# A grouped convolution with its weights held in the array, in two half-width tiles, and y turned inside SBUF by VectorE

### What does this kernel compute?

```python
# layer 0: grouped convolution along the 512 positions, 9 taps, 4 groups of 8 channels
out = lax.conv_general_dilated(x, weight, (1,), [(4, 4)],
                               dimension_numbers=('NCH', 'OIH', 'NCH'), feature_group_count=4)
y = out + (c @ c_weight.T)[:, :, None] + bias[None, :, None]
x = x + ffn(y)                       # D = 512: base = y @ W_base.T + b_base
                                     # top 2 of 8 experts, LoRA of rank 16 each
# layer 1: each sample has its own 32 x 32 matrix over the channels
z = einsum('boi,bih->boh', agg_w, x) + agg_b[:, :, None]
x = x + ffn(z)
```

### Which lines change?

- The convolution swaps its operands. The weights of a group, 128 rows by 64 columns for 8 output positions by 8 channels, are stationary, and the data move. x is laid out in HBM as two windows of 16 positions that start 8 positions apart, so that one window holds all that 8 outputs need. A tile takes 8 matmuls (4 groups by 2 windows) of 128 x 64 stationary and 128 moving columns; window 0 writes PSUM rows 0 to 63, window 1 rows 64 to 127.
- In the loop the convolutions of three tiles run together in every third step, each into a PSUM bank of its own. x has three buffers, and a tile of it is 512 KB where it was 384 KB.
- The result has (position, channel) in the partitions. VectorE adds the bias and then turns each 32 x 32 block with its transpose, from y0 into y_raw (three buffers). The scratch tensor for y is gone, as are the stores and loads of it, the 16 small copies that moved tile 0, and the way of the bias through HBM.
- The bias of the convolution for all tiles is made by four matmuls in the opening.
- In a step, turn_hw of layer 1 stands before the mixing product, and b_product of layer 1 before the second product of layer 0. ScalarE and VectorE have a few operations in another order.

```diff
+            def convolve(slot, out):
+                for g in range(GROUPS):
+                    for window in range(WINDOWS):
+                        rows = slice(window * REACH * CG, (window + 1) * REACH * CG)
+                        last = mm(out[rows, :].rearrange("p (n g b) -> p n g b", g=GROUPS, b=NB)[:, :, g, :], conv_w[:, g, :],
+                                  x_win[slot][:, g * WINDOWS + window, :].rearrange("p (n b) -> p n b", b=NB),
+                                  start=True, stop=True, skip_group_check=True)
+                        if g == GROUPS - 1:
+                            last.then_inc(s["conv"], 1)
...
-                for g in range(GROUPS):
-                    mm(ps_conv[:, g * P:(g + 1) * P], x[:, g, :], conv_w[:, g, :], start=(g == 0), stop=False,
-                       skip_group_check=True)
-
-                for pair in range(PAIRS):
-                    out = ps_conv[:, 2 * pair * P:2 * (pair + 1) * P].rearrange("p (g x) -> p g x", g=2)
-                    last = mm(out[:, :, P // 2:], x[:, GROUPS + pair, :],
-                              conv_w[:, GROUPS + pair, :].rearrange("p (g x) -> p g x", g=2),
-                              start=False, stop=True, skip_group_check=True)
-                last.then_inc(s["conv"], 1)
...
+            def conv_three(t):
+                pe.wait_ge(s["y0"], t)
...
+                pe.wait_ge(x_loaded, 16 * (t - LOOP_FROM + 1))
+                for n in range(UNROLL):
+                    convolve((LOOP_FROM + 2 + n) % UNROLL, ps_conv[n])
...
-            def step(t, has):
+            def step(t, slot, has):
                 first_product(0, t)
+                if has(-2):
+                    turn_hw(1, t - 2)
                 mix_product(t - 1)
                 if has(-2):
-                    turn_hw(1, t - 2)
+                    b_product(1, t - 2)
                 second_product(0, t)
-                if has(-2):
-                    b_product(1, t - 2)
-                if has(2):
+                if isinstance(t, int) and t == 2:
                     conv(t + 2)
+                elif has(2) and slot == 0:
+                    conv_three(t + 2)
                 first_product(1, t - 1, before_low=lambda: turn_hw(0, t))
                 b_product(0, t)
                 second_product(1, t - 1)
...
+            def conv_out(t, slot, out=ps_conv[0]):
+                dve.wait_ge(s["conv"], 2 * (t + 1))
...
+                v.tensor_tensor(y0[:, :].rearrange("p (c b) -> p c b", b=NB), out[:, :].rearrange("p (c b) -> p c b", b=NB),
+                                the_bias.unsqueeze(2).to_broadcast([P, SPT * GROUPS, NB]), ALU.add).then_inc(s["y0"], 1)
+                dve.wait_ge(s["y0"], t + 1)
+                need(dve, s["yl"][0], t - UNROLL)
+                v.transpose(y_raw[slot][:, :, :].rearrange("p k (c o) -> p c k o", o=CG),
+                            y0[:, :].rearrange("p (c b) -> p c b", b=NB)).then_inc(s["yt"], 1)
...
-            def step(t, has):
+            def step(t, slot, has):
                 choose(0, t)
                 if has(-2):
                     turned_hw(1, t - 2)
-                turned1(t - 1)
+                gate(0, t)
                 if has(-2):
                     result(t - 2)
-                gate(0, t)
+                turned1(t - 1)
                 if has(2):
-                    conv_out(t + 2)
+                    conv_out(t + 2, (slot + 2) % UNROLL, ps_conv[0 if isinstance(t, int) and t < LOOP_FROM else slot])
```

More of the change, by code:

```diff
@@ L70 @@
 UNROLL = 3
[L71 to L74, removed]
+ROUNDS = (TILES - 2 - LOOP_FROM) // UNROLL - 1
+assert LOOP_FROM + (ROUNDS + 1) * UNROLL == TILES - 2 and LOOP_FROM % UNROLL == 0
 LINKS = [4, 5]
@@ L81 @@
 WEIGHED = slice(EQUAL.stop, EQUAL.stop + 2 * E)
-PACK = {"condT": N, "cw": C, "W0": P, "W1": P, "W2": E, "side": C, "b0": 1, "b1": 1,
+PACK = {"condT": N, "cw": C, "W0": P, "W1": P, "W2": E, "side": GROUPS, "b0": 1, "b1": 1,
         "b2": E, "ident": P, "iota": E, "own": SPT * E}
@@ L132, in build @@
         column_sums = sb("column_sums", [P, AR + D])
-        x_first = sb("x_first", [P, XCOLS, P])
-        x_raw = sb("x_raw", [P, XCOLS, P])
+        x_win = [sb(f"x_win{n}", [P, XWIN, P]) for n in range(UNROLL)]
         x_tok = sb("x_tok", [P, D])
         xb = sb("xb", [P, D])
-        y0_first = sb("y0_first", [P, D])
         y0 = sb("y0", [P, D])
-        y_first = sb("y_first", [P, KT, P])
-        y_raw = sb("y_raw", [P, D])
+        y_raw = [sb(f"y_raw{n}", [P, KT, P]) for n in range(UNROLL)]
         x1 = sb("x1", [P, D])
@@ L199, in need, with stages @@
             eng.wait_ge(semaphore, value)
-        def stages(eng, step, last_step=None):
+        def stages(eng, step):
             def at(t):
-                (step if t < LAST - 1 else last_step or step)(t, lambda k: 0 <= t + k < TILES)
+                step(t, t % UNROLL, lambda k: 0 <= t + k < TILES)
             for t in range(2, LOOP_FROM):
@@ L211, in stages @@
                 t = i * UNROLL + LOOP_FROM
-                for j in range(UNROLL):
-                    step(t + j, lambda k: True)
-            at(LAST - 1)
+                for slot in range(UNROLL):
+                    step(t + slot, slot, lambda k: True)
+            for t in range(LOOP_FROM + ROUNDS * UNROLL, LAST):
+                at(t)
         def turned(y, t):
-            return ps_hwT[1] if isinstance(t, int) and t in (0, LAST) else ps_hwT[y]
+            return ps_hwT[2] if isinstance(t, int) and t in (0, LAST) else ps_hwT[y]
         def out_banks(y, t):
@@ L346, in step @@
                     store(t - 2)
-                if has(2):
-                    store_y(t + 2)
-                    load_y(t + 2)
+                if has(5):
+                    load_x(t + 5, (slot + 5) % UNROLL)
             load_tok(2)
-            store_y(3)
-            load_y(3)
+            for t in range(LOOP_FROM + 2, LOOP_FROM + 4):
+                load_x(t, t % UNROLL)
             stages(sp, step)
@@ L367, in conv @@
             def conv(t):
-                if isinstance(t, int) and t == 0:
+                if t == 0:
                     pe.wait_ge(l_conv, 16)
                 need(pe, s["y0"], t)
[L371 to L376, removed]
@@ L386, in conv @@
-                last.then_inc(s["conv"], 1)
+                pe.wait_ge(x_opening[t], 16)
+                convolve(t % UNROLL, ps_conv[0])
+            def conv_three(t):
+                pe.wait_ge(s["y0"], t)
+                if isinstance(t, int) and t == LOOP_FROM + 2:
+                    pe.wait_ge(sums_ready, 2)
+                pe.wait_ge(x_loaded, 16 * (t - LOOP_FROM + 1))
+                for n in range(UNROLL):
+                    convolve((LOOP_FROM + 2 + n) % UNROLL, ps_conv[n])
@@ L475, in mix_product @@
                 for k in range(KT):
[L476 removed]
+                    last = mm(ps_mix[:, k * P:(k + 1) * P], x1[:, k * P:(k + 1) * P], mixing(t), start=True, stop=True)
                 last.then_inc(s["mix"], 1)
@@ L542, in _ @@
             turn_probabilities()
-            pe.wait_ge(cond_more, 3)
-            for n in range(1, 4):
-                biases_product(n, some_cond[:, n, :]).then_inc(cb_mm, 1)
             conv(1)
@@ L565, in _ @@
             second_product(1, 0)
-            def last_step(t, has):
-                first_product(0, t)
-                turn_hw(1, t - 2)
-                mix_product(t - 1)
-                b_product(1, t - 2)
-                second_product(0, t)
-                first_product(1, t - 1, before_low=lambda: turn_hw(0, t))
-                b_product(0, t)
-                second_product(1, t - 1)
-            stages(pe, step, last_step)
+            stages(pe, step)
             first_product(0, LAST)
@@ L664, in turned1, with step @@
                 copy(features(1, t, HI)[:, :, :], mixed()).then_inc(s["yh"][1], 1)
-            def step(t, has):
+            def step(t, slot, has):
                 if has(-2):
                     turned_hw(1, t - 2)
+                weigh(0, t)
                 turned1(t - 1)
-                weigh(0, t)
-                high_y(t + 1)
+                high_y(t + 1, (slot + 1) % UNROLL)
                 turned_hw(0, t)
@@ L942, in step @@
                 gate(1, t - 1)
-            biases(0, 1)
+            biases()
             scores()
             probabilities()
-            first_conv_out()
+            conv_out(0, 0)
             turned_probabilities()
-            dve.wait_ge(s["y0"], 1)
-            for n in range(SPT):
-                move_first(2, n)
-            move_first(3, 2)
-            move_first(3, 3)
-            biases(1, 3)
-            conv_out(1)
+            conv_out(1, 1)
             low_wa_part(0, FIRST_KS, 1)
@@ L1025, in form_x1b, with step @@
                 g.tensor_tensor(dst[:, :], x1[:, :], base_bias[:, :], ALU.add).then_inc(s["x1b"], 1)
-            def step(t, has):
+            def step(t, slot, has):
                 form_base_bias(t - 1)
```

(30 more changed lines are left out.)

235 lines of the change are left out of this document (72 added, 163 removed).

### What did one profiled run look like?

How to read it: one execution, slowest core, us unless ns; L and a number is a source line. 1 busy time by engine, 2 the same in 40 slices (tenths; PEclk the granted TensorE clock), 3 DMA queues, 4 the chain that set the end, 5 groups by cost and what they waited for, 6 DMA issues and landing times.

```text
span 378.4 us, 8431 instructions
## 1 busy us (share of the span) xinstructions
PE 369.4 (98%) x2649; PEld 361.5 (96%) x2649; DVE 206.8 (55%) x834; ACT 125.2 (33%) x372; POOL 174.7 (46%) x144
## 2 busy tenths in 40 slices
PE   8969999999999999999999999999999999999996
PEld 7659999999999999999999999999999999999995
DVE  3638655555455555545555554555555455555545
ACT  2543432233233223323322332333233233323331
POOL 5329644534553453455345345534544553454550
PEclk9989999999999999999999999999999999999999
DMA  8936745333444433343443334344334434433101
GB/s 275 395 108 202 188 126 147 133 114 124 140 129 133 152 126 113 122 140 129 132 147 130 113 123 141 130 131 146 131 113 122 141 130 130 146 131 111 56 29 56
DMA packets 41051, 51.91 MB, mean 137 GB/s; under 512 B 7184, under 2 KB 23344, under 8 KB 41040
## 3 DMA queue, kind: packets, MB, share of 16 engines
q1 hardware_dynamic: 40368, 51.26, 42.4%
q10 hardware_dynamic: 672, 0.52, 0.5%
HBM read 34.70 MB, written 17.06 MB: 137 GB/s over the span
## 4 chain that ended last, share of the span: by engine, by line
PE 88%; POOL 4%; DMA 3%; issue 2%; DVE 1%; ACT 0%; DVEq 0%; POOLq 0%
PE ps_out L425 34%; PE ps_out L439 23%; PE ps_out L462 12%; PE ps_mix L476 7%; PE ps_conv L378 7%; PE ps_conv L383 3%; DMA y_scratch<-y 2%; POOL yT L1007 1%; PE ps_out L483 1%; PE ps_t L448 1%; POOL xb L1013 1%; PE ps_out L448 1%; DMA y_raw<-y_scratch 1%; POOL base_bias L1070 1%; POOL k_sums L1062 1%
## 5 line engine op out<-in xcount | busy, mean ns | idle before, releaser
L425 PE MATMUL ps_out<-wa,yT 128*128 128x392 f32 x756 | 152.0, 348 | 0.0
L425 PEld LDWEIGHTS ps_out<-wa,yT 128*128 128x128 f32 x756 | 130.5, 189 | 1.4
L439 PE MATMUL ps_out<-wb,yT 128*128 128x256 f32 x756 | 103.1, 286 | 0.0
L439 PEld LDWEIGHTS ps_out<-wb,yT 128*128 128x128 f32 x756 | 94.4, 189 | 0.0
L1007 POOL TENSOR_TENSOR yT<-y_raw,yT 128x512 fp32r<-128x512 f32 x31 | 40.0, 1292 | 92.9 <-ACT yT L598 92.9
L1018 POOL TENSOR_TENSOR base_bias<-passed,bias 128x512 f32<-128x512 f32 x31 | 40.0, 1291 | 91.1 <-ACT passed L649 91.1
L462 PE MATMUL ps_out<-lb_w,hwT 128*128 128x256 f32 x384 | 57.1, 284 | 4.3 <-ACT hwT L598 4.0
L462 PEld LDWEIGHTS ps_out<-lb_w,hwT 128*128 128x128 f32 x384 | 52.2, 189 | 5.2 <-issue 4.0
L1013 POOL TENSOR_TENSOR xb<-x_tok,bias 128x512 f32<-128x512 f32 x32 | 42.3, 1320 | 2.2 <-DMA bias<-in_bias 2.2
L598 ACT ACTIVATE hwT<-ps_t 128x128 fp32r<-128x128 f32 x34 | 9.5, 278 | 98.8 <-PE ps_t L448 98.8
L833 DVE MAX8 top<-ps_out 128x8 f32<-128x8 f32 x64 | 10.9, 170 | 51.5 <-issue 50.2
(11 more groups left out here) (101 smaller groups left out, 338.2 us busy)
## 6 DMA issues: line engine op xcount, KB each, us to landing
x_raw<-in_x_phase SPq DMA_DIRECT2D x30, 384.0 KB, 3.4
x_tok<-in_x_tok SPq DMA_DIRECT2D x32, 256.0 KB, 2.6
out<-res SPq DMA_DIRECT2D x31, 256.0 KB, 2.0
y_scratch<-y SPq DMA_DIRECT2D x30, 256.0 KB, 2.2
y_raw<-y_scratch SPq DMA_DIRECT2D x30, 256.0 KB, 2.7
wa_raw<-in_wa SPq DMA_DIRECT2D x2, 784.0 KB, 8.8
wb_raw<-in_wb SPq DMA_DIRECT2D x2, 512.0 KB, 8.1
x_first<-in_x_phase SPq DMA_DIRECT2D x2, 384.0 KB, 5.7
```

The costliest lines, as they stand in the source:

```text
L425: last = mm(out_banks(y, t)[:, 0, 0:AR + DH], features(y, t, dp)[:, k, :], wa[y][:, wp, k, :], start=(n == 0 and k == 0), stop=(n == len(S ...
L439: last = mm(out_banks(y, t)[:, 1, OUT], features(y, t, dp)[:, k, :], wb[y][:, wp, k, :], start=(n == 0 and k == 0), stop=False, skip_group ...
```

### How long did it take before?

| | value |
|---|---|
| time, median of 3 | 380.01 us |
| time of the profiled execution | 380.2 us |
| its span | 378.4 us |
| PE busy | 369.4 us (98%) |
| DVE busy | 206.8 us (55%) |
| ACT busy | 125.2 us (33%) |
| POOL busy | 174.7 us (46%) |
| mean granted TensorE clock | 0.995 of full speed |
| moved by DMA | 51.91 MB |

### Did it help?

Faster: a run takes 2.8% less time than it did.

The changed kernel takes 369.01 us (median of 4 runs, 367.09 to 369.34) against 379.87 us: a ratio of 0.972, 95% interval 0.967 to 0.978; a fifth run, which the median leaves out, took 372.04 us. Unaltered and run again beside three of the experiments (the windows in blocks, one tile in every step, the old order) it took 369.67 us against 379.6 (0.975, interval 0.972 to 0.977). The other experiments ran on other chips beside the kernel before alone, whose medians there were 379.03 to 379.69 us.

The account below looks back on a forecast made before the run. TensorE, busy for 98% of the span, was taken to bound the kernel where the change acts. The terms summed as 380 - 7 - 4 + 2 = 371 us, with 370 predicted as likeliest and a range of 362 to 382.

Parts of the forecast that it names:

- The half-width matmuls run side by side: Convolution on TensorE: two windows writing different halves of PSUM rows overlap, so four pairs take 0.89 us a tile.
- The danger that I named: Convolution: half-width matmuls run one after another, 1.78 us a tile, 391 us in all; chance of slower 0.16.
- 7 us in the loop: Loop convolutions: three tiles together take 3.0 us against 3.75; about 29 tiles save 0.25 us each.
- 4 us in the opening: Opening: TensorE's 3.65 us idle behind y's store and 0.42 us wait for tile 0's copies go, less weight-load delays.
- one more in the likeliest case: Opening: it shortens by more than its one wait, making 370 us likeliest instead of the sum of 371.
- the weight loads might hold something back: Opening: the 4 us gain is less whatever the weight loads then hold back; no size given.
- VectorE has room for the turn: VectorE: a 128x512 transpose per tile near 0.69 us, 0.8 with the wait, fits its idle time.
- 2 us for the new order of a step: Steps: layer 1's hwT is needed sooner while VectorE still chooses experts, costing 0.05 to 0.1 us a step.

Follow-up runs that it names:

- the windows in blocks: Changed kernel with the convolution's four matmuls of window 0 first, then the four of window 1: 376.08 us, ratio 0.992 to the kernel before.
- one tile in every step: Changed kernel with the loop's convolutions made one tile in every step instead of three in every third: 372.59 us, ratio 0.983 to the kernel before.
- the old order: Changed kernel with each step's operations ordered as in the kernel before, still three tiles in every third step: 388.34 us, ratio 1.025 to the kernel before.

### Why was the prediction right?

370 us was predicted and 369.0 measured. The main cause that was forecast, half-width matmuls that run side by side, is the one that the runs show; that the total fits to 1 us is in part luck, since errors of the terms cancel. The terms one by one:

**The half-width matmuls run side by side: right, and it decides the outcome.** I took eight half-width matmuls at the price of four full ones, 0.89 us a tile, and 3.0 us for three tiles with the switches, against 3.75 before. Three tiles take 2.77 us in the trace, and 2.85 with what the product ahead of them loses; a pair of records starts every 109 ns, 0.87 us a tile. With both windows sent to the same half of the PSUM rows, all else alike, three tiles took 5.39 us and the kernel 393.4 us. So the main cause of the gain is that two matmuls with 64 stationary columns, writing different halves of the PSUM rows, work at the same time. The danger that I named, serial matmuls with 391 us, has about that size; it does not happen.

**7 us in the loop: 8 us.** A step fell from 11.03 to 10.74 us, 27 times. I had 3.75 us for three tiles before and 3.0 after, 0.25 us a tile; the steps show 3.75 and 2.89. A step without a convolution takes 9.78 us, with a group of three tiles 12.67 and with a single tile 10.92, and so the switch in and out of the half-width tiles costs 0.26 us, near the 0.3 that I had allowed, and a tile 0.875 us, near the 0.89. Of the 0.29 us a step, 0.12 come from the new matmuls at one tile a step (374.5 us with the step's products in their old order), and 0.17 from making three tiles together. By my own terms it would have been 0.06 and 0.19: batching is the larger part, as the prediction implied without saying so.

**4 us in the opening, and one more in the likeliest case: 3.3 us.** ScalarE's wait of 5.2 us for the store of y and TensorE's 3.65 us behind it went, and the first product of tile 0 starts 2.2 us earlier (1.5 in another trace of the same kernel). But 2.2 us of new idle time stand before the first product of tile 1: VectorE makes the low part of the second weights (2.31 us) before the residual that TensorE needs. I had subtracted nothing for it, though I wrote that the weight loads might hold something back; it was the splitting of the weights on VectorE, not the loads. With the residual put first that wait was gone and the kernel took 368.0 us. About half of the 2.31 us is VectorE waiting in its turn: the same instruction takes 1.21 to 1.22 us in five other traces where GpSimd does nothing beside it. Issuing the load of y later in the old kernel, which takes ScalarE's wait out of the way, gave nothing clear (378.7 against 379.4 us), for a wait of 3.45 us then stood ahead of the next product: the trip through HBM was the bound.

**VectorE has room for the turn: right.** It takes 0.71 us a tile; I had 0.69. With the turn made twice, the loop was 0.1 us slower over 27 steps, and the opening 0.4 us.

**2 us for the new order of a step: wrong, it costs nothing to speak of.** I feared that TensorE would wait for hwT of layer 1. No wait for it is in the loop; the order costs 0.01 us a step (10.92 against 10.91 us, one tile a step in either order). What I had not seen is what it is for: with the old order and three tiles in every third step, TensorE waits 0.88 us for VectorE to read the bank that it is about to overwrite, in 19 steps, and the kernel takes 388.3 us, more than before the change. In the old kernel the convolution in every step had covered that read. By itself the new order gives nothing (381.2 us in the old kernel, none of the loss in the loop).

The errors, 1 us too little in the loop, 1 us or more too much in the opening and 2 us for a cost that is not there, cancel to 1 us, and that is luck. How the gain splits within the opening, between the copies of tile 0, the trip of y and the way of the bias through HBM, was not separated.

### What carries over to other kernels?

In this kernel a matmul with half of the stationary columns costs a full one, and is worth using only where another for the other half stands near it in the stream; then a pair costs one. Collect such work, because the change in and out costs 0.26 us each time. When work is collected from every step into every third, ask what it had covered in the steps that it leaves: a read of a PSUM bank that was hidden by 1.25 us of convolution turned into 0.88 us of waiting, until the order of the step was changed with it.

### What did the runs show of the hardware that was not expected?

- Half-width matmuls need not alternate. In blocks of four for one half and four for the other, 48 records took 3.48 us, against 2.77 alternating and 5.39 all in one half: so work for the other half is found some records ahead. The first record of a block started right behind the fifth of the eight before it, three records ahead of its place in the program. Whether it can be more was not tested. Matmul records thus started out of program order.
- Going to half-width tiles and back costs 0.26 us between fp32r products, by the lengths of the steps with no, one and three tiles (9.78, 10.92 and 12.67 us). Behind an fp32 product the entry costs 0.18 us instead of 0.08.
- VectorE's turn of 128x512 fp32 in blocks of 32x32, written with strides, takes 712 ns, about as much as an addition of that size (684 to 692).
- A subtraction of 128x1024 on VectorE, with both inputs in SBUF, takes 1.21 to 1.22 us where GpSimd runs nothing beside it (in five traces of these kernels), 2.29 to 2.32 us where a GpSimd addition or subtraction had started ahead of it and had 1.2 us left, and 1.73 us where that had 0.65 us left. In the kernel before, where VectorE's subtraction (1.22 us) started first, GpSimd's took 1.79 us instead of 1.28. So the one that comes second waits for the other; in the changed kernel this is about half of the 2.31 us in the opening.
- TensorE's clock falls to 1.2 GHz for a stretch of most openings, also in the first 15 us of some runs (mean 0.89 there), and about 2 us of a run's time hang on whether and where that falls: after the same idle time of 2.19 us the same twelve matmuls took 2.37 us in one trace of the changed kernel and 3.92 in the other. With the load of y issued later, the 12 matmuls that followed 3.45 us of idle time took 3.93 us instead of 2.4.
